# Long attention: the maxima's three bf16 parts are split by GpSimd ahead of the turn, turned by TensorE as bf16, and copied out by ScalarE

### Which function is being tuned?

```python
def _L0_attn_ref(x, ln_w, ln_b, wq, wk, wv, wo):
    y = _layernorm(x, ln_w, ln_b)
    q = jnp.einsum('bsd,hde->bhse', y, wq)      # 16 heads of 8
    k = jnp.einsum('bsd,hde->bhse', y, wk)
    v = jnp.einsum('bsd,hde->bhse', y, wv)
    scores = jnp.einsum('bhse,bhte->bhst', q, k) / math.sqrt(HEAD)
    causal = jnp.triu(jnp.full((seq_len, seq_len), -jnp.inf, dtype=scores.dtype), k=1)
    scores = scores + causal
    weights = jax.nn.softmax(scores, axis=-1)
    attn = jnp.einsum('bhst,bhte->bshe', weights, v)
    attn = attn.reshape(*attn.shape[:-2], -1)
    out = attn @ wo
    return out + x
...
x = x + 0.5 * _L0_ffn_ref(_layernorm(x, axis=-1), ...)
x = x + _L0_attn_ref(_layernorm(x, axis=-1), ...)
x = x + 0.5 * _L0_ffn_ref(_layernorm(x, axis=-1), ...)
```

### What does the change do?

DVE no longer splits the turned maxima from PSUM (four operations on 16 x 256). GpSimd splits the 32 columns ahead of the turn, on 128 partitions (four operations of 128 x 32, each waiting for the one before), after its mask of step 3; its spread of V moves from step 3 to step 4. PE turns the 48 columns (three parts of 16 heads) of each half as a bf16 matmul against the bf16 identity, in step 5 in place of step 4, directly ahead of the projection. ScalarE copies the 48 x 256 result to SBUF in one copy, in step 5 behind that step's exponential; the copy releases `shared`. The DMAs read the new layout.

```diff
--- before.py
+++ after.py
@@ -1076,8 +1076,9 @@
         mx3 = kT[:, 12, 0:3 * HEADS].rearrange("p (h c) -> p h c", c=3)
         negm = kT[:, 15, 0:KB * HEADS].rearrange("p (a h) -> p a h", a=KB)
         rec = kT[:, 7, 0:KB * 4].rearrange("p (a j) -> p a j", a=KB)
-        m_rest = [qT[0:HEADS, 12 + i, :] for i in range(2)]
-        m_parts = qT[0:HEADS, 14:16, :].rearrange(flat).bitcast(BF16)[:, 0:3 * B].rearrange("p (c t) -> p c t", c=3)
+        m_left = kT[:, 12, 64:64 + KB * HEADS].rearrange("p (a h) -> p a h", a=KB)
+        m_split = kT[:, 15, 64:64 + 3 * HEADS].bitcast(BF16).rearrange("p (a c h) -> p a c h", a=KB, c=3)
+        m_parts = qT[0:3 * HEADS, 14, :].bitcast(BF16)[:, 0:B]
 
         def attention_half():
             def sm(name):
@@ -1286,11 +1287,11 @@
 
             counted = sm("counted")
             m_in = [sm(f"m_in{u}") for u in range(3)]
-            mp_ready, st_done, exp_done, masked, pv_done, sums_copied, vp_ready, \
-                shared_ps, shared_free, heads_done, outT_ready, rec_ready, dve_own = credited = [sm(n) for n in (
-                    "mp_ready", "st_done", "exp_done", "masked", "pv_done",
+            split_own, split_ready, mp_ready, st_done, exp_done, masked, pv_done, sums_copied, vp_ready, \
+                shared_ps, shared_free, heads_done, outT_ready, rec_ready = credited = [sm(n) for n in (
+                    "split_own", "split_ready", "mp_ready", "st_done", "exp_done", "masked", "pv_done",
                     "sums_copied", "vp_ready", "shared_ps", "shared_free", "heads_done", "outT_ready",
-                    "rec_ready", "dve_own")]
+                    "rec_ready")]
             pv_bank, shared = banks[2], banks[3]
 
 
@@ -1328,7 +1329,8 @@
                     def send_maxima(at):
                         sp.wait_ge(mp_ready, done(at.b))
                         for c in range(3):
-                            sp.dma_start(qs[at.v][MROW + c:MROW + c + 1, :, :], m_parts[:, c:c + 1, :])\
+                            sp.dma_start(qs[at.v][MROW + c:MROW + c + 1, :, :],
+                                         m_parts[c * HEADS:(c + 1) * HEADS, :].rearrange("h (c t) -> h c t", c=1))\
                               .then_inc(m_in[at.v], 16)
 
                     def sequence(at, first, last):
@@ -1361,6 +1363,18 @@
                                                    V[:, bass.ds(at.b * KB + a, 1), :]
                                                    .rearrange("p a (h d) -> p (a h) d", d=HD))
                         ins.then_inc(vp_ready, 1)
+
+                    def split_maxima(at):
+                        own = at.b * 3
+                        wait_count(m_ready, done(at.b))
+                        pool.tensor_copy(m_split[:, :, 0, :], negm).then_inc(split_own, 1)
+                        wait_count(split_own, done(own))
+                        pool.tensor_tensor(m_left, negm, m_split[:, :, 0, :], ALU.subtract).then_inc(split_own, 1)
+                        wait_count(split_own, done(own + 1))
+                        pool.tensor_copy(m_split[:, :, 1, :], m_left).then_inc(split_own, 1)
+                        wait_count(split_own, done(own + 2))
+                        pool.tensor_tensor(m_split[:, :, 2, :], m_left, m_split[:, :, 1, :], ALU.subtract)\
+                            .then_inc(split_ready, 1)
 
                     def sequence(at, first, last):
                         for pr in range(PAIRS):
@@ -1370,18 +1384,23 @@
                                                pattern=[[0, 4], [1, P]], channel_multiplier=-1)\
                                 .then_inc(masked, 1)
                             if pr == 3 and not last:
+                                split_maxima(at.next())
+                            if pr == 4 and not last:
                                 spread_v(at.next())
 
+                    split_maxima(At(0, 0))
                     spread_v(At(0, 0))
                     all_sequences(pool, sequence)
 
                 @block.tensor
                 def _(pe):
                     def maxima_rows(b, n):
-                        pe.wait_ge(m_ready, done(b))
+                        pe.wait_ge(split_ready, done(b))
                         pe.wait_ge(shared_free, done(n - 1))
                         for a in range(KB):
-                            ins = pe.transpose(shared[0:HEADS, a * P:(a + 1) * P], negm[:, a, :], ident[:, :])
+                            ins = pe.matmul(shared[0:3 * HEADS, a * P:(a + 1) * P],
+                                            m_split[:, a, :, :].rearrange("p c h -> p (c h)"), identb[:, :],
+                                            start=True, stop=True)
                         ins.then_inc(shared_ps, 1)
 
                     def scores_t(at, pr):
@@ -1446,7 +1465,7 @@
                                     sums_to_tokens(before_, 3)
                                 if pr == 3:
                                     turn_heads(before_)
-                            if pr == 4 and not last:
+                            if pr == 5 and not last:
                                 maxima_rows(next_.b, use(at.b, MAXIMA))
                             if pr == 5 and not first:
                                 project(before_, last)
@@ -1480,6 +1499,15 @@
                                                  else sum_use(at.b - 1, g + 2)))
                         act.activation(sums[g % 2], pv_bank[:, 0:B], ACT.Copy).then_inc(sums_copied, 1)
 
+                    def copy_maxima(at, n):
+                        act.wait_ge(shared_ps, done(n))
+                        if at.c:
+                            last_ = at.next(-1)
+                            act.wait_ge(m_in[last_.v], last_.turn * 48 + 48)
+                        act.activation(m_parts, shared[0:3 * HEADS, 0:B], ACT.Copy).then_inc(shared_free, 1)
+                        act.wait_ge(shared_free, done(n))
+                        act.sem_inc(mp_ready, 1)
+
                     def copy_heads(at, skipped=0):
                         act.wait_ge(shared_ps, done(use(at.b + 1, TURN) - skipped))
                         act.activation(heads_outT, shared[:, 0:B], ACT.Copy).then_inc(shared_free, 1)
@@ -1497,31 +1525,18 @@
                                 copy_sums(at.next(-1), 3)
                             if pr == 3 and not first:
                                 copy_heads(at.next(-1))
+                            if pr == 5 and not last:
+                                copy_maxima(at.next(), use(at.b, MAXIMA))
                             if pr in (3, 5, 7):
                                 copy_sums(at, (pr - 3) // 2, last)
 
+                    copy_maxima(At(0, 0), 0)
                     all_sequences(act, sequence)
                     copy_sums(At(0, S - 1), 3, 1)
                     copy_heads(At(0, S - 1), 1)
 
                 @block.vector
                 def _(dve):
-                    def split_maxima(at, n):
-                        dve.wait_ge(shared_ps, done(n))
-                        src = shared[0:HEADS, 0:B]
-                        if at.c:
-                            last_ = at.next(-1)
-                            dve.wait_ge(m_in[last_.v], last_.turn * 48 + 48)
-                        own = at.b * 2
-                        dve.tensor_copy(m_parts[:, 0, :], src).then_inc(dve_own, 1)
-                        dve.wait_ge(dve_own, done(own))
-                        dve.tensor_tensor(m_rest[0], src, m_parts[:, 0, :], ALU.subtract).then_inc(shared_free, 1)
-                        dve.wait_ge(shared_free, done(n))
-                        dve.tensor_copy(m_parts[:, 1, :], m_rest[0]).then_inc(dve_own, 1)
-                        dve.wait_ge(dve_own, done(own + 1))
-                        dve.tensor_tensor(m_parts[:, 2, :], m_rest[0], m_parts[:, 1, :], ALU.subtract)\
-                           .then_inc(mp_ready, 1)
-
                     def normalise(at, g, skipped=0):
                         dve.wait_ge(shared_ps, done(sum_use(at.b, g) - skipped))
                         src = shared[:, 0:B].rearrange("p (a j c) -> p a j c", a=KB, c=32)
@@ -1554,8 +1569,6 @@
                                     normalise(before_, 2)
                                 if pr == 2:
                                     normalise(before_, 3)
-                            if pr == 4 and not last:
-                                split_maxima(next_, use(at.b, MAXIMA))
                             if pr == 5 and not first:
                                 add(before_, last)
                             if pr == 6:
@@ -1567,7 +1580,6 @@
                             if pr == 3 and not last:
                                 combine(dve, next_.b)
 
-                    split_maxima(At(0, 0), 0)
                     for h in range(HEADS // 2):
                         maxima(dve, 1, h)
                     all_sequences(dve, sequence)
```

### Where does the old version spend its time?

The page is one execution under the profiler, slowest core; times in us unless marked ns, Lnnn a source line. Parts: engine busy times, 40 slices in busy tenths (PEclk is TensorE's granted clock), DMA queues, the critical chain, the costliest instruction groups (busy, mean ns, idle before and its releaser), DMA issues. The chain is left out here.

```text
span 1195.0 us, 23717 instructions
## 1 busy us (share of the span) xinstructions
PE 902.1 (75%) x7371; PEld 725.3 (61%) x7371; DVE 801.5 (67%) x2399; ACT 394.1 (33%) x736; POOL 472.5 (40%) x572
## 2 busy tenths in 40 slices
PE   2898979108999924669999999689797910999991
PEld 1556769107999922446666666446576810899991
DVE  5499998604555566768888887449999750455554
ACT  1733221102222202525555556573332110222220
POOL 1000078772545581324333334100018776355551
PEclk9989799558999966969999999889988955899996
DMA  8996011002322230542111111000001101232226
GB/s 148 174 236 174 1 32 42 32 24 77 107 73 84 73 141 1 167 125 57 56 54 54 55 55 30 1 1 1 1 1 39 35 28 44 57 104 76 69 71 211
DMA packets 106645, 84.01 MB, mean 70 GB/s; under 512 B 18286, under 2 KB 95830, under 8 KB 105040
## 3 DMA queue, kind: packets, MB, share of 16 engines
q1 hardware_dynamic: 88160, 66.08, 21.6%
q0 software_dynamic: 9216, 12.40, 3.3%
q10 hardware_dynamic: 9200, 4.66, 1.4%
HBM read 42.74 MB, written 46.73 MB: 75 GB/s over the span
## 5 line engine op out<-in xcount | busy, mean ns | idle before, releaser
L948 POOL DMA_INDIRECT answers<-prodQ,answer_at x160 | 155.3, 971 | 169.8 <-DVE prodQ L924 122.7
L883 ACT ACTIVATE prodQ<-pair 128x1024 f32<-128x1024 f32 x80 | 81.9, 1024 | 300.0 <-PE pair L845 300.0
L712 POOL DMA_INDIRECT queue<-Z,put_at x128 | 149.7, 1169 | 41.2 <-issue 37.8
L892 DVE TENSOR_SCALAR prodQ<-bank,lnp 128x256 f32<-128x256 f32 x80 | 43.5, 543 | 173.8 <-PE bank L834 173.8
L845 PE MATMUL pair<-prodQ 128*128 128x256 f32 x640 | 157.2, 390 | 2.8 <-DVE prodQ L892 2.1
L636 PEld LDWEIGHTS pair<-ident,prodV 128*128 128x128 f32 x1088 | 132.7, 200 | 43.4 <-DVE prodV L564 35.4
L855 PE MATMUL bank<-prodQ 128*128 128x128 f32 x1280 | 155.7, 275 | 0.0
L1131 DVE TENSOR_REDUCE kT<-bank 128x3 f32<-128x384 f32 x256 | 134.9, 552 | 30.4 <-PE bank L1123 23.8
L636 PE MATMUL pair<-ident,prodV 128*128 128x128 f32 x1088 | 143.0, 288 | 15.2 <-DVE prodV L564 15.2
L855 PEld LDWEIGHTS bank<-prodQ 128*128 128x128 f32 x1280 | 149.4, 192 | 0.1
L1369 POOL TENSOR_SCALAR_AFFINE_SELECT prodV<-prodV 128x512 f32<-128x512 f32 x128 | 81.5, 637 | 141.2 <-ACT prodV L1494 141.0
(11 more groups left out here) (210 smaller groups left out, 1745.6 us busy)
## 6 DMA issues: line engine op xcount, KB each, us to landing
queue<-blank SPq DMA_DIRECT2D x2, 5280.0 KB, 36.4
prodQ<-queue SPq DMA_DIRECT2D x80, 132.0 KB
answers<-blank SPq DMA_DIRECT2D x2, 4096.0 KB, 29.3
prodQ<-in_L_ffn_moe_w_dram SPq DMA_DIRECT2D x32, 256.0 KB, 3.1
prodQ<-q_parts SPq DMA_DIRECT2D x33, 128.0 KB
V<-answers SPq DMA_DIRECT2D x16, 256.0 KB, 6.9
kT<-answers ACTq DMA_DIRECT2D x16, 256.0 KB, 7.6
q_parts<-kT SPq DMA_DIRECT2D x16, 192.0 KB, 2.6
```

The lines of the kernel that those rows point to most:

```text
L712: pool.indirect_dma_start(queue, bass.IndirectOffsetOnAxis(ap=put_at[k][:, j:j + 1], axis=0), Z2[:, j, :], None, bounds_check=E * CAP - 1, ...
L883: act.activation(hidden[q % 2].rearrange("p a b -> p (a b)"), st_ps[q % 2][:, :, :].rearrange("p a c -> p (a c)"), ACT.Gelu).then_inc(h_re ...
L948: pool.indirect_dma_start(answers, bass.IndirectOffsetOnAxis(ap=answer_at[q % NCH][:, a:a + 1], axis=0), ye[q % 2][:, a * D:(a + 1) * D], ...
```

### How long did it take before?

| what | value |
|---|---|
| median of three runs | 1201.45 us (1194.74 to 1201.71) |
| the profiled execution | 1196.9 us, its span 1195.0 us |
| busy over the span | PE 902.1 us, DVE 801.5, ACT 394.1, POOL 472.5 |
| granted PE clock, stretch 540 to 740 us | 1.00 |
| first instruction of the split (L1516), two sequences in a row | starts at 611.78 and 626.20 us: 14.42 us for one sequence |
| DVE in the split of one sequence | from 611.78 us until its next reduce at 613.32 us |

### What happened to the run time?

Slower: a run takes 1.6% more time than it did.

The changed kernel takes 1217.24 us (1216.73 to 1222.51, six runs) against 1200.18 us before (1194.74 to 1203.55): 1.0163 times the time, with a 95% interval of 1.0128 to 1.0197. It is slower by 17 us, where 1196.5 us was forecast. The profiled execution took 1216.73 us, its span is 1213.3 us: 18.3 us more than before.

What follows compares the result with a forecast made beforehand. PE's idle time, 1.1 us a sequence, was taken as the bound. Removing 1.1 to 1.2 us and adding about 0.9 left 0.2 to 0.4, or 0.3 x 16 = 5 us: 1196.5 us, range 1186 to 1206.

Steps and rivals of the forecast that it cites:

- PE is nearly full and DVE's freed time is not gained as such: Attention's loop: PE busy 37.00 of 40 us, DVE 33.74; the 1.54 us that DVE sheds does not bound the gain.
- GpSimd's four operations cost nothing: On GpSimd: about 1.2 us more a sequence, but the masks delayed are needed two steps later, so no cost.
- The 0.41 us wait that was counted as removed: PE's wait for the combined maxima ahead of the turn: its 0.41 us would go.
- the projection starts about 0.9 us later: On PE: `shared`, released by ScalarE's copy behind step 5's exponential, comes at about 613.6, where the projection began at 612.68.
- 1.1 to 1.2 us of waits go from PE: Per sequence on PE: two waits (0.41, most of 0.44 us), about 0.2 of the turn and small waits removed.
- The 0.44 us wait in step 6: PE's wait at 615.85, where DVE was behind after the split and the addition: most of 0.44 us would go.
- a saving of 0.09 and not of 0.2 us: PE's turn of the maxima: bf16 in place of f32 saves about half of 0.38 us, estimated 0.2.
- a gain of 0.3: Net gain in each sequence of the loop: 0.2 to 0.4 us, taken as 0.3 x 16 = 5 us.
- The sum's own terms: PE's balance per sequence: 1.1 to 1.2 us removed, about 0.9 us added, stated as leaving 0.2 to 0.4 us.
- PE's idle time bounds the gain: In the attention's loop: PE idles 1.1 us of each 14.42 us sequence, and that limits the gain.
- the clock stays at 1.00: PE's granted clock in the loop: given as 1.00 from the profile before, with no change forecast.
- The strongest way to the other side: PE waits 1 us or more for ScalarE, DVE starves: 0.6 us more a sequence, 1211 us; slower by over 1%: 0.08.

### Why was the prediction wrong?

**The main cause.** In the changed kernel PE stands idle twice in step 5 of each sequence, 0.52 us ahead of its turn of the maxima, for GpSimd's split, and 0.47 to 0.56 us ahead of the projection, for ScalarE's copy. In seven of the last 13 sequences its granted clock falls to the lower level (0.50) behind that for some 3.5 us and takes the sequence from 14.95 to 16.4 us: 7 x 1.44 = 10.1 of the 17.4 us that the loop grew by. With these idle stretches filled by useless matmuls, the clock stayed at 1.00 and the loop lost 10.6 us, the kernel 13.1 us (1217.24 to 1204.14). The rest, 13 x 0.54 = 7.0 us, is the difference of 14.95 to 14.41 us that remains at full clock, and comes from the order of the waits. With PE's turn and projection and DVE's addition moved behind work that was ready, and all of the change's work kept, a sequence took 14.5 us and the kernel 1200.51 us: the loss is a matter of order and not of the work moved.

Point by point:

- **That PE is nearly full and DVE's freed time is not gained as such** held. DVE's busy time fell by 1.1 us a sequence (1.54 us was the stretch that its split took up), and it stood idle for 1.9 us ahead of its addition.
- **That GpSimd's four operations cost nothing** is the first step that failed. The prediction priced the chain at about 1.2 us and asked only which masks it delays. It takes 1.6 us, since 0.17 to 0.18 us lie between each two, and its result is what the turn waits for: 0.52 us on PE. The 0.41 us wait that was counted as removed only changed its releaser. A wait of that size costs 0.24 us a sequence, measured between two kernels that differ only in whether PE's turn stands ahead of or behind work that is ready (14.71 and 14.47 us).
- **That the projection starts about 0.9 us later** was near. It started 2.50 us behind the combination of the maxima in place of 1.53 us. The reason given was wrong, though: not the exponential of step 5 held the copy back (it ended at 617.19, the turn began at 617.54), but the late turn.
- **That 1.1 to 1.2 us of waits go from PE** failed with the second point. The 0.44 us wait in step 6 did go, but the turn as bf16 took 0.29 us in place of 0.38, a saving of 0.09 and not of 0.2 us. At full clock the balance was a loss of 0.54 us a sequence (PE idle 0.31 us more, busy 0.24 us more), not a gain of 0.3. The sum's own terms, 1.1 to 1.2 less 0.9, give 0.2 to 0.3 us, not the 0.2 to 0.4 that it states.
- **That PE's idle time bounds the gain** was not broken, but the bound was no measure of what can be had. With both new waits covered PE idled only about 0.5 us a sequence, against 1.0 before, and a sequence still took 14.5 us. In no kernel here did the time freed on DVE shorten a sequence.
- **That the clock stays at 1.00** was taken over from the row of before without a word, and is the largest miss: 10 of the 17 us. Before, PE's longest waits in a sequence, 0.41 and 0.44 us, ended 4.6 us apart. Now 0.52 and 0.47 us end 0.8 us apart. With the projection alone moved back the waits were 0.52 and 0.71 us, more in all, but 3.8 us apart, and the clock stayed at 1.00. That points to their nearness and not to their sum; no run varied the distance alone.

The strongest way to the other side, PE waiting 1 us or more for ScalarE and DVE giving nothing back, forecast 0.6 us more for each sequence and 1211 us. At full clock 0.54 us came, with a wait for ScalarE of half that size; what it lacked was the clock.

**What stays open.** Why six of 13 sequences with the same waits kept the full clock is not known; the long ones came in twos with one short one between, and the last of them alone. Also open is what holds the kernel with all waits covered at 14.5 us a sequence: from 540 to 740 us DVE waits in it 92 times for a score bank, 34.5 us in all, and in the kernel before 66 times, 19.0 us. So the exchange of the two banks is a suspect, but that was not tested. The kernel with filled idle time and the one with turn and projection moved had the same loop of 222.5 us and medians 5.9 us apart (1204.14 and 1209.99). In their profiled executions the first combination of maxima started at 522.18 and 528.15 us, so that difference lies ahead of the loop, in code that is the same. Differences of a few microseconds between whole kernels are therefore no measure of the loop.

### What carries over to other kernels?

When work leaves the second busiest engine, price the new chain of hand-overs from its input to the first instruction of the busiest engine that needs it, and put the consumer behind work that is ready; if the consumer moves, everything that waits for its result (here DVE's addition between two reductions) has to move too. On PE two short waits close together can cost more than their sum: here the granted clock fell behind them in seven of 13 sequences, at 1.44 us each. So look at small windows of PE's busy time and clock, and fill the idle stretch with matmuls as a test that tells what the clock costs from what the waits cost. A chain of tiny operations on GpSimd cost about 0.4 us for each link here (128x32).

### What did the runs show of the hardware?

Two idle stretches of PE of 0.5 us within 1.3 to 1.4 us were followed by a granted clock of 0.50 for some 3.5 us in seven of 13 sequences. With sixteen matmuls of 128x128 in those stretches it stayed at 1.00.

Between two dependent operations of 128x32 on GpSimd 0.17 to 0.18 us passed, and the operations took 0.21 to 0.24 us. With the same four operations on DVE 0.03 to 0.04 us passed between two, and those undisturbed took 0.18 to 0.21 us.

A DVE cast of 128x32 from f32 to bf16 in SBUF took 181 ns with GpSimd at rest and about 646 ns when it started just behind GpSimd's affine select, for instance at 604.32 against 604.30 us, ending at 604.97 against 604.93 us. Of the 16 executions of this line, the one with no affine select beside it, at 527.31 us, took 181 ns. The Trainium skill, "SBUF — State Buffer", section "Who interferes with whom", says that DVE's casts can run in a mode that needs the port pair it shares with GpSimd, and that the later of the two waits for the whole of the other's instruction. The trace agrees: the two ends lie 0.04 us apart. The subtraction of 128x32 ahead of it, with GpSimd at rest, took 0.19 us.
